# Graph network kernel: a one-column memset and a wait on GpSimd after each indirect gather

**Profile.** How to read it: one execution, slowest core, us unless ns; L and a number is a source line. 1 busy time by engine, 2 the same in 40 slices (tenths; PEclk the granted TensorE clock), 3 DMA queues, 4 the chain that set the end, 5 groups by cost and what they waited for, 6 DMA issues and landing times. The chain is left out here.

```text
span 4245.7 us, 51658 instructions
## 1 busy us (share of the span) xinstructions
PE 3025.1 (71%) x18384; PEld 2307.5 (54%) x18384; DVE 3194.1 (75%) x2736; ACT 2668.2 (63%) x2894; POOL 2112.3 (50%) x1901
## 2 busy tenths in 40 slices
PE   4888888899999999997655545555555556555543
PEld 3777776678888888885433333333333334343333
DVE  8999999855555555556887778787787878787875
ACT  3666666544454444443877777777787877777753
POOL 6122200051210210122777777777777777777765
PEclk7888888999999999998777877777777777778775
DMA  4344433399999999996767676666667576767642
GB/s 132 128 137 135 133 125 123 128 336 301 308 303 303 302 306 303 315 312 219 221 190 208 176 204 190 190 201 186 200 182 212 178 215 178 206 187 201 193 132 72
DMA packets 407052, 878.01 MB, mean 207 GB/s; under 512 B 48152, under 2 KB 207121, under 8 KB 406913
## 3 DMA queue, kind: packets, MB, share of 16 engines
q1 hardware_dynamic: 315632, 740.30, 54.5%
q0 software_dynamic: 60512, 120.89, 10.5%
q10 hardware_dynamic: 30768, 15.26, 1.2%
HBM read 654.44 MB, written 221.82 MB: 206 GB/s over the span
## 5 line engine op out<-in xcount | busy, mean ns | idle before, releaser
L1204 POOL DMA_INDIRECT hgat<-x_rows,edge_src x1568 | 1638.0, 1045 | 486.8 <-issue 486.8
L902 PE MATMUL psum<-wide,hp 128*128 128x490 f32 x4704 | 1095.4, 394 | 15.2 <-DVE wide L992 14.2
L902 PEld LDWEIGHTS psum<-wide,hp 128*128 128x128 f32 x4704 | 884.1, 189 | 207.6 <-issue 14.7
L1308 PE MATMUL psum<-v_sb,a 128*128 128x128 f32 x3136 | 643.5, 372 | 390.6 <-DVE a L1351 390.6
L1308 PEld LDWEIGHTS psum<-v_sb,a 128*128 128x128 f32 x3136 | 600.6, 276 | 490.2 <-DVE a L1351 467.4
L825 ACT CAST wide<-gran 128x1470 fp32r<-128x1470 bf16 x336 | 478.1, 1423 | 581.6 <-PE psum L902 573.6
L992 DVE CAST wide<-gran 128x1960 fp32r<-128x1960 bf16 x336 | 446.1, 1328 | 436.0 <-PE psum L902 430.2
L613 PEld LDWEIGHTS psum<-hi_hot,lo_hot 128*128 128x128 bf16 x7840 | 545.4, 155 | 216.1 <-issue 67.8
L530 ACT CAST stage<-psum 128x490 bf16<-128x490 f32 x784 | 451.8, 576 | 306.2 <-PE psum L613 297.7
L613 PE MATMUL psum<-hi_hot,lo_hot 128*128 128x49 bf16 x7840 | 573.4, 219 | 93.1 <-DVE hi_hot L406 91.9
L798 POOL DMA_INDIRECT x_sb<-h_rows,last_i x147 | 178.2, 1212 | 891.6 <-DMA h_rows<-h_out 857.6
(11 more groups left out here) (220 smaller groups left out, 3854.6 us busy)
## 6 DMA issues: line engine op xcount, KB each, us to landing
gran<-step_counts SPq DMA_DIRECT2D x336, 857.5 KB, 6.6
dist<-weight_by_step SPq DMA_DIRECT2D x196, 512.0 KB, 4.3
running_products<-rows_e SPq DMA_DIRECT2D x49, 2048.0 KB, 20.0
step_counts<-stage SPq DMA_DIRECT2D x112, 857.5 KB, 5.1
ef<-in_edge_attr SPq DMA_DIRECT2D x49, 1792.0 KB
hgat<-x_rows,edge_src POOLq DMA_INDIRECT x1568, 6.7
kn<-keep_and_norm_of_steps SPq DMA_DIRECT2D x48, 490.0 KB, 8.3
ef<-in_edge_attr SPq DMA_DIRECT2D x49, 240.0 KB
```

Of the source, the lines that this page charges most:

```text
L902: last = nc.tensor.matmul(y, hps[:, 7 * g + t, part, :], wide[:, r, :, t * IS:(t + 1) * IS], start=first, stop=last_)
L1204: pool.indirect_dma_start(out=hgat[:, f % U, s, :], out_offset=None, in_=x1_d, in_offset=bass.IndirectOffsetOnAxis(ap=edge_src[:, s, f:f + ...
L1308: last = nc.tensor.matmul(z[:, at:at + D], a1[:, f.parity(), at:at + P], v2_sb[:], start=False, stop=c == C4 - 1)
```

**Starting point.**

| what | value |
|---|---|
| median of three | 4240.6 us (4239.19 to 4248.6) |
| profiled execution, its own time | 4247.55 us |
| span of its trace | 4245.7 us |
| mean granted TensorE clock, share of full | 0.834 |
| GpSimd busy, whole span | 2112.3 us (50%) |
| VectorE busy, whole span | 3194.1 us (75%) |
| ScalarE busy, whole span | 2668.2 us (63%) |
| TensorE matmuls busy, whole span | 3025.1 us (71%) |
| product stage's gathers, first and last start | 2006.2 and 4120.9 us |
| last stage's gathers, first and last start | 4164.72 and 4226.10 us |

**Reference program.**

```python
def _L1_gnn_ref(h, edge_feat, dist, src, dst, W1, b1, W2, b2, W3, b3):
    ...
    bf = jnp.exp(coeff * (dist[:, None] - centers[None, :]) ** 2)
    bf = ssp(bf @ W1 + b1)
    bf = ssp(bf @ W2 + b2)
    cut = jnp.where(dist < R_MAX, 0.5 * (jnp.cos(jnp.pi * dist / R_MAX) + 1.0), 0.0)
    msg = h[src] * edge_feat * bf * cut[:, None]
    agg = jax.ops.segment_prod(msg, dst, num_segments=n_nodes)
    out = ssp(agg @ W3 + b3)
    return out
x = _layernorm(x + _L0_gnn_ref(x, ...), axis=-1)
x = _layernorm(x + _L1_gnn_ref(x, edge_attr_128, edge_weight, src, dst, ...), axis=-1)
```

**Change tried.** One tile of 128 partitions by one float32 column, `breath`, and one semaphore are added. After each of the 1,568 gathers of the product stage and each of the 49 gathers of the last stage, GpSimd writes zero to this tile, and waits until that memset has signalled, before it goes on to its next instruction. Nothing reads the tile. EPP is 1,568, the number of gathers in the product stage. The gathers themselves, the other engines and all other waits are the same.

```diff
+        breath, s_breath = sb("breath", [P, 1]), sem("s_breath")
...
                             pool.indirect_dma_start(out=hgat[:, f % U, s, :], out_offset=None, in_=x1_d,
                                                     in_offset=bass.IndirectOffsetOnAxis(ap=edge_src[:, s, f:f + 1], axis=0)
                                                     ).then_inc(s_gt[f % U], 16)
+                            nc.gpsimd.memset(breath[:], 0.0).then_inc(s_breath, 1)
+                            pool.wait_ge(s_breath, STREAMS * f + s + 1)
...
                             pool.indirect_dma_start(out=prod[:, t, :], out_offset=None, in_=run_d,
                                                     in_offset=bass.IndirectOffsetOnAxis(ap=last_row[:, t:t + 1], axis=0)
                                                     ).then_inc(s_pg[g], 16)
+                            nc.gpsimd.memset(breath[:], 0.0).then_inc(s_breath, 1)
+                            pool.wait_ge(s_breath, EPP + t + 1)
```

**Predicted.** GpSimd's back-to-back gathers were taken as the bound. Memset 0.10 us, signal and wait 0.05 to 0.1, holding 0.05: about 0.22 us times 1617 gathers, 356 us, giving 4597, rounded to 4595 us, range 4390 to 4800 us.

**After the run.** New time over old: 1.0714, so slower.

The changed kernel takes 4547.47 us (median of 8 runs, 4542.29 to 4554.53); the kernel before, run beside it, takes 4244.2 us. The ratio is 1.0714, with a 95% interval of 1.0701 to 1.0727: 303 us slower. The profiled execution spans 4545.1 us, with a mean granted TensorE clock of 0.813 of full speed.

What follows compares the result with a forecast made beforehand.

Steps and rivals of the forecast that it cites:

- GpSimd paces, and everything added on it is on the path: Product stage: GpSimd's back-to-back gathers set the pace, so 356 us added there lie nearly all on the path.
- The memset takes 0.10 us on the path: Behind each of 1617 gathers on GpSimd: the one-column memset adds 0.10 us, as at the kernel's start.
- The wait adds 0.05 to 0.1 us, and the 0.30 us gap stays: Behind each GpSimd memset: signal and wait add 0.05 to 0.1 us; the gather's 0.30 us set-up gap should stay.
- VectorE holds the memset for 0.05 us more: On GpSimd: the memset touches SBUF, so VectorE's SBUF-only operations can hold it like a gather, adding 0.05 us per gather.
- The strongest way to the other side: Memset and wait fit the 0.30 us gap, gathers leave VectorE's SBUF-only operations, saving some 78 us: 4163 us; faster: chance 0.07.

**Why the time rose by 303 us, and where the prediction was right and wrong.**

The main cause is the wait, not the memset, and it acts twice. GpSimd paces the product stage with 1568 gathers back to back. A memset that nobody waits for promptly disappears in the 0.30 us that stand ahead of each gather: with the wait moved to the memset of eight gathers earlier (and the memsets spread over 16 columns), the kernel took 4243.06 us against 4245.29 us before. The prompt wait brings the period of a free gather from 1.25 to 1.33 us. Half of the loss is this slot: with VectorE's two operations on SBUF-only inputs cut to a 128th of their size, the kernels with and without memset and wait took 4240.01 and 4089.03 us, 151 us apart. The other half is gathers held by these two operations, that is, gathers that start beside one of them and last over 1 us, up to 2 us, instead of 0.945 us. Held gathers rose from 178 to 357, and the time of the gathers above 0.945 us each rose from 156 to 304 us. The 0.08 us do this in two places. Four periods take 5.32 us instead of 5.00 us, so that the fourth gather behind the last one of a step starts inside the first of the two operations instead of just ahead of it. Most of the 94 us of excess added at this operation come from there. And the gather behind one held by the first operation starts 0.09 us inside the second, where it is held, instead of at its very start, where it was not: 55 us.

The cut of the two operations took 307 us from the changed kernel and 156 us from the one before, as the excess of 304 and 156 us in the timelines says. The difference, 151 us, and the slot's 151 us add up to the loss by arithmetic, whatever the cause; the evidence is that each of them agrees with its count in the traces, 148 us of holding and 146 us of slot, with 5 us more in the last stage. Another run left the amount of work, the memsets and the waits alone and placed the second operation directly behind the first: it took 4352.11 us, 195 us less than the changed kernel, and the excess fell by 194 us.

**GpSimd paces, and everything added on it is on the path: right.** The stage grew by 295 us and VectorE's wait for gathered rows by 304 us, from 419.6 to 723.2 us.

**The time: in the range, but two of three terms were wrong.** Forecast were 4595 us, in a range of 4390 to 4800 us, and 0.22 us per gather over 1617 gathers; measured were 4547.47 us and, over the 1568 gathers of the product stage, 295 us or 0.188 us per gather. Its three terms came out so:

- *The memset takes 0.10 us on the path.* The size is right: it lasts 113 ns. But alone it adds nothing: without a prompt wait it lies in the gap ahead of the gather.
- *The wait adds 0.05 to 0.1 us, and the 0.30 us gap stays.* This step failed. Behind the waited-for memset the gap is 0.27 us, so memset, signal and wait add 0.08 us together, not 0.17 us. The gap was read as the gather's own fixed set-up; the late wait showed that other GpSimd work fits into it. Some 22 of the 151 us are another thing: after every 96 gathers 1.74 us lie between two gathers in place of 0.38 us, 16 times in the stage. With them the slot comes to 146 us over 1568 gathers, 0.093 us each.
- *VectorE holds the memset for 0.05 us more.* This step failed too. The 85 memsets that lie inside one of VectorE's two operations lasted 115 ns at most, as long as the others. It was the gathers that were held more, by 94 ns in the mean (1045 to 1139 ns). The forecast took the 0.1 us of holding that the kernel before shows per gather as a constant beside its new term, where it depends on when each gather starts.

So the slot was estimated too high by 0.08 us per gather (0.17 against 0.093) and the holding too low by 0.04 us (0.05 against 0.094). The errors cancelled in half, and the point stood 48 us above the measurement. That it stood so near is in part luck: the rise in held gathers, half of the loss, was not foreseen.

**The strongest way to the other side** was that memset and wait fit into the gap and move gathers away from VectorE's SBUF-only operations, for 4163 us. It did not come about. Its first half is true of the memset alone; the wait does not fit. Its second half went the other way: the shift moved gathers into these operations.

**What to carry to other kernels.**

When an engine paces back to back, ask of an added instruction whether the engine has to wait for it at once: the instruction may lie in a gap that already stands there, and the prompt wait breaks that overlap. Where another engine can hold the pacing one, its holds are not a constant but depend on the two cadences: one held instruction sets the start of the next, so a shift of under 0.1 us can double the holds, and a reordering of the other engine's operations can take half of them away (195 us here, with no work removed). A small shift adds up over the instructions between two meetings: here four times 0.08 us. Read it by listing the start of each long instruction beside the operations of the other engine, not from the mean.

**What was not expected of the hardware.**

- A held gather's end is fixed by VectorE, not by its own start: 0.81 to 0.83 us after the end of the operation whose two inputs both lie in SBUF, whether it began 0.09 or 0.26 us into it. With two such operations 0.03 us apart, the held gather still ended 0.81 us after the first.
- A one-column memset between gathers cost nothing measurable as long as the wait for it came late: 1.25 us per gather with and without it.
- With the prompt wait, 1.74 us lay between two gathers after every 96th (16 times; beside the memsets that is 26.0 us of idle time, which the profile puts down to issue). With the late wait, and the same number of instructions on GpSimd, no time between two gathers was over 0.32 us, the memset included. The profile names no releaser for it and no run was made on it, so its cause stays open.
